# One block kernel: the loads of x put first, and the first group's early attention and h turned in another way

### What does this kernel compute?

```python
x = x + tanh(g_xattn) * attention(key=ctx, value=ctx, query=layernorm(x))   # sim = K Q^T / sqrt(128), softmax over keys
h = layernorm(x)
shared = relu(h @ up_w) ** 2 @ down_w                # 512 -> 1024 -> 512
latent = (h @ fc1_w) @ expert_w                      # 512 -> 256 -> 256
routed = (latent * sum(top_2(h @ gate_w))) @ fc2_w   # 256 -> 512
x = x + tanh(g_ffn) * (layernorm(shared + routed) * gamma + beta)
```

### What was edited?

The loads of x go ahead of both loads of context. In the front the second q is made, transposed and copied ahead of work on the first batch's scores. In `first_both` both q of batches 2 and 3, both scores and both attentions stand ahead of all but one of the `down` steps; their exponentials stay in the bank of the scores; `down` steps of the two batches alternate. Their h is written by `write_h`, loaded by `load_h_blocks`, turned by VectorE in `turn_h` and split from there, as in later groups; the two TensorE transposes are gone. The first group's `up` takes its twelve products of one column block as four hi by hi, four hi by lo and four lo by hi.

```diff
         def exp_at(n, b):
-            return tok_bank[:, b * TOK:(b + 1) * TOK] if is_second(n) else down_bank[b][:, 0:TOK]
-
-        turned_h_bank = [tok_bank, ctx_bank]
+            return down_bank[b][:, 0:TOK]
+
+        turned_h_bank = tok_bank
         turned_half_bank = [latT_bank, up_bank[1]]
...
             def load_h_blocks(n, b):
-                sp.wait_ge(h_written[b], 16 * (n - 1))
+                sp.wait_ge(h_written[b], 16 * n)
+                if n == 1:
+                    sp.wait_ge(lo_ready["down0"], lo_done("down0"))
                 for a in range(BLOCKS):
...
             load_x(0, 0)
+            load_x(0, 1)
             load_ctx(0, 0)
-            load_x(0, 1)
             load_ctx(0, 1)
...
                 load_ctx(2, b)
+            for b in range(PAIR):
+                write_h(1, b)
+                load_h_blocks(1, b)
             for b in range(PAIR):
...
             def transpose_h(n, b):
...
-
-                if b:
-                    pe.wait_ge(x1_ready, nth(n, b))
-                else:
-                    pe.wait_ge(qT_ready, nth(n, b) if is_first(n) else nth(n, b) + 1)
-                    if not is_first(n):
-                        pe.wait_ge(probs_lo_ready, nth_split(n, PAIR - 1))
-                transposed(turned_h_bank[b], normed[:, b, :], hT_made)
+                pe.wait_ge(qT_ready, nth(n, b))
+                transposed(turned_h_bank, normed[:, b, :], hT_made)
             def transpose_h_half(a):
...
+            def up_by_parts(j, c):
+
+                to, columns = up_of(j)[:, c * GT:(c + 1) * GT], slice(c * P, (c + 1) * P)
+                for k in range(KH):
+                    pe.matmul(to, up_hi[:, j, k, columns], hT_hi[:, k, :], start=k == 0, stop=False)
+                if j == 0 and c == 0:
+                    pe.wait_ge(hT_lo_ready, nth(0, PAIR - 1))
+                    pe.wait_ge(hT_lo_half_ready, 1)
+                for k in range(KH):
+                    pe.matmul(to, up_hi[:, j, k, columns], hT_lo[:, k, :], start=False, stop=False)
+                pe.wait_ge(lo_ready[f"up{j}"], lo_done(f"up{j}"))
+                for k in range(KH):
+                    mm = pe.matmul(to, up_lo[:, j, k, columns], hT_hi[:, k, :], start=False, stop=k == KH - 1)
+                return mm
+
             def up(g, j):
...
                 if j == 0 and is_first(g):
-                    pe.wait_ge(hT_lo_ready, nth(g, 0))
-                    pe.wait_ge(hT_lo_half_ready, 1)
+                    pe.wait_ge(hT_hi_ready, nth(g, PAIR - 1))
+                    pe.wait_ge(hT_hi_half_ready, 1)
                     pe.wait_ge(ctxT_ready, PAIR)
...
                 pe.wait_ge(hi_ready[f"up{j}"], 1)
+                if is_first(g):
+                    for c in range(PAIR):
+                        mm = up_by_parts(j, c)
+                    mm.then_inc(up_made, 1)
+                    return
                 pe.wait_ge(lo_ready[f"up{j}"], lo_done(f"up{j}"))
...
                     for ks in (range(0, KH // 2), range(KH // 2, KH)):
-                        if j == 0 and c == 0 and ks[0] and is_first(g):
-                            pe.wait_ge(hT_lo_ready, nth(g, PAIR - 1))
                         mm = product(up_of(j)[:, c * GT:(c + 1) * GT],
...
             def down(g, b, j):
-                if j == 0 and is_first(g):
-                    pe.wait_ge(exp_ready, nth(g, b) + PAIR)
-                elif j == 0 and not is_last(g):
+                if j == 0 and not is_last(g):
                     pe.wait_ge(probs_lo_ready, nth_split(g, b) + PAIR)
...
                 up(g, 0)
+                transpose_q(n, 0)
                 up(g, 1)
+                transpose_q(n, 1)
                 up(g, 2)
-                transpose_q(n, 0)
+                scores(n, 0)
+                scores(n, 1)
                 up(g, 3)
-                transpose_q(n, 1)
-                scores(n, 0)
+                attend(n, 0)
                 latent(g, 0)
-                scores(n, 1)
+                attend(n, 1)
                 down(g, 0, 0)
...
                 transpose_latent(g, 0)
+                down(g, 1, 0)
                 down(g, 0, 1)
-                attend(n, 0)
                 transpose_latent(g, 1)
+                down(g, 1, 1)
                 down(g, 0, 2)
-                attend(n, 1)
+                down(g, 1, 2)
                 down(g, 0, 3)
                 routed(g, 0)
-                down(g, 1, 0)
-                transpose_h(n, 0)
-                down(g, 1, 1)
-                transpose_h(n, 1)
-                down(g, 1, 2)
                 down(g, 1, 3)
...
             pe.wait_ge(ident_ready, 1)
+            transpose_q(0, 0)
             transpose_ctx(0, 0)
-            transpose_q(0, 0)
+            transpose_q(0, 1)
             transpose_ctx(0, 1)
...
             spread_gates()
-            transpose_q(0, 1)
+            scores(0, 1)
             transpose_expert()
             place_x(0)
-            scores(0, 1)
             attend(0, 0)
...
             def exponentials(n, b):
...
                 act.wait_ge(rstd_ready["x"], nth(n, b))
-                if is_second(n):
-
-                    act.wait_ge(qT_ready, nth(n, PAIR - 1))
-                    if b:
-                        act.wait_ge(probs_lo_ready, nth_split(n, b) - 1)
                 act.activation(exp_at(n, b), down_bank[b][:, 0:TOK], ACT.Exp, bias=neg_max[:, b, :], scale=rstd["x"][:, b, :],
...
                     act.wait_ge(lat_made, nth(n, b) - PAIR)
-                copied(hT_hi[:, :, tokens(b)], chunks(turned_h_bank[b]),
+                copied(hT_hi[:, :, tokens(b)], chunks(turned_h_bank),
                        hT_hi_ready)
...
             def shifted_q(n, b):
...
                 square(g, 0)
+                for b in range(PAIR):
+                    v_hi_part(n, b)
                 split_hi("down0")
-                v_hi_part(n, 0)
                 relu(g, 1)
...
                 split_hi("down1")
-                v_hi_part(n, 1)
                 relu(g, 2)
                 square(g, 2)
+                for b in range(PAIR):
+                    exponentials(n, b)
                 split_hi("down2")
                 relu(g, 3)
-                exponentials(n, 0)
                 square(g, 3)
                 scaled(g, 0)
-                exponentials(n, 1)
                 split_hi("down3")
+                latT_hi_part(g, 0)
                 scaled(g, 1)
-                latT_hi_part(g, 0)
+                scale_affine()
                 latT_hi_part(g, 1)
-                scale_affine()
                 for b in range(PAIR):
                     shifted_q(n + 1, b)
-                hT_hi_part(n, 0)
-                hT_hi_part(n, 1)
+                for b in range(PAIR):
+                    whole_hT_hi(n, b)
             def both(g):
...
             x_hi_part(0)
+            qT_part(0, 0)
             ctxT_part(0, 0)
-            qT_part(0, 0)
             x_hi_part(1)
...
             def turn_h(n, b):
                 def turned_is_free():
-                    if n == 2:
+                    if n == 1:
                         dve.wait_ge(lo_ready["down1"], lo_done("down1"))
...
                         dve.wait_ge(hT_lo_ready, nth(n, b) - PAIR)
-                turn_blocks(hT_whole[:, b, :, :], h_blocks[:, b, :, :], h_blocks_loaded[b], n - 1, n, b, hT_made, turned_is_free)
+                turn_blocks(hT_whole[:, b, :, :], h_blocks[:, b, :, :], h_blocks_loaded[b], n, n, b, hT_made, turned_is_free)
             def whole_hT_lo(n, b):
...
             def make_h(n, b):
...
                 x1, to = x1_whole(n, b), normed[:, b, :]
-                if is_first(n) or is_second(n):
+                if n < 2:
                     dve.wait_ge(qT_made, nth(n, b))
-                else:
-
-                    if n == 2:
-                        dve.wait_ge(hT_made, nth(n, b) - PAIR)
+                elif n == 2:
+                    dve.wait_ge(hT_made, nth(n, b) - PAIR)
+                if not is_first(n):
                     x1 = x1.rearrange("p (k a r) -> p k a r", k=KH, a=BLOCKS)
...
             def hT_lo_part(n, b):
                 dve.wait_ge(hT_hi_ready, nth(n, b))
-                rest(hT_lo[:, :, tokens(b)], chunks(turned_h_bank[b]),
+                rest(hT_lo[:, :, tokens(b)], chunks(turned_h_bank),
                      hT_hi[:, :, tokens(b)], hT_lo_ready)
...
             def make_h_half(a):
...
             def first_both():
                 g, n = 0, 1
-                make_q(n, 0)
+                square_lo_part(g, 0)
                 turn_ctx(n, 0)
-                square_lo_part(g, 0)
-                make_q(n, 1)
+                qT_part(n, 0)
                 turn_ctx(n, 1)
+                qT_part(n, 1)
                 square_lo_part(g, 1)
-                qT_part(n, 0)
                 shift_of_x(n + 1, 0)
+                score_max(n, 0)
+                score_max(n, 1)
                 square_lo_part(g, 2)
-                qT_part(n, 1)
```

(48 more changed lines are left out.)

### What did one profiled run look like?

One profiled execution on the slowest core, in us unless ns is written; L12 is line 12 of the kernel. 1 busy time (PEld: TensorE's weight loads), 2 busy tenths in 40 slices (PEclk: granted clock), 3 DMA queues, 4 the chain that ended last, 5 costly groups with the idle time before them and its releaser, 6 DMA issues.

```text
span 148.8 us, 2738 instructions
## 1 busy us (share of the span) xinstructions
PE 141.0 (95%) x916; PEld 127.0 (85%) x916; DVE 97.1 (65%) x237; ACT 67.1 (45%) x125; POOL 57.1 (38%) x67
## 2 busy tenths in 40 slices
PE   7998899999999999999999999999999999999960
PEld 7774599989788899999888999998788999988950
DVE  1878877958885795858866998588429722332523
ACT  5659699987451108744213068351221245640000
POOL 1238999999919804301163114314301100000101
PEclk9999999999999999999999999999999999999999
DMA  5999999937634521553356411113430131200202
GB/s 151 340 359 362 344 255 333 263 99 199 205 141 107 175 75 71 141 172 112 88 171 205 108 71 71 35 35 124 143 86 0 71 110 38 67 6 0 75 0 71
DMA packets 22769, 20.37 MB, mean 137 GB/s; under 512 B 5732, under 2 KB 17252, under 8 KB 22756
## 3 DMA queue, kind: packets, MB, share of 16 engines
q1 hardware_dynamic: 19348, 18.64, 40.2%
q10 hardware_dynamic: 2880, 1.05, 2.6%
q0 software_dynamic: 528, 0.52, 2.3%
HBM read 14.70 MB, written 4.98 MB: 132 GB/s over the span
## 4 chain that ended last, share of the span: by engine, by line
PE 81%; POOL 6%; DMA 5%; DVE 3%; ACT 1%; issue 1%; DVEq 0%
PE down_bank L509 12%; PE down_bank L511 12%; PE down_bank L510 12%; PE up_bank L511 6%; PE up_bank L510 6%; PE up_bank L509 6%; POOL up_lo L1434 6%; DMA fc_lo<-raw 5%; PE down_bank L546 4%; PE lat_bank L509 3%; PE lat_bank L510 3%; PE lat_bank L511 3%; PE up_bank L522 2%; PE latT_bank L511 1%; PE ctx_bank L516 1%; PE tok_bank L511 1%
## 5 line engine op out<-in xcount | busy, mean ns | idle before, releaser
L509 PE MATMUL up_bank<-hT_hi,up_hi 128*128 128x256 f32 x96 | 27.3, 284 | 0.4 <-DVE hT_lo L1062 0.4
L511 PE MATMUL up_bank<-hT_hi,up_lo 128*128 128x256 f32 x96 | 27.2, 283 | 0.0
L510 PE MATMUL up_bank<-hT_lo,up_hi 128*128 128x256 f32 x96 | 27.1, 283 | 0.0
L509 PE MATMUL down_bank<-down_hi,act_hi 128*128 128x512 f32 (+1 forms) x72 | 26.8, 372 | 0.0
L511 PE MATMUL down_bank<-down_hi,act_lo 128*128 128x512 f32 (+1 forms) x72 | 26.4, 366 | 0.0
L510 PE MATMUL down_bank<-down_lo,act_hi 128*128 128x512 f32 (+1 forms) x72 | 26.4, 366 | 0.0
L1444 POOL TENSOR_TENSOR rstd_y<-rstd_y,neg_half 128x1 f32<-128x1 f32 x8 | 4.4, 547 | 50.2 <-DVE rstd_y L1073 43.8
L1444 POOL TENSOR_TENSOR rstd_x<-rstd_x,neg_half 128x1 f32<-128x1 f32 x16 | 9.8, 639 | 27.0 <-DVE rstd_x L1073 17.9
L509 PEld LDWEIGHTS up_bank<-hT_hi,up_hi 128*128 128x128 f32 x96 | 18.4, 191 | 1.0 <-DVE hT_lo L1062 0.8
L510 PEld LDWEIGHTS up_bank<-hT_lo,up_hi 128*128 128x128 f32 x96 | 18.4, 191 | 0.2
L511 PEld LDWEIGHTS up_bank<-hT_hi,up_lo 128*128 128x128 f32 x96 | 18.4, 191 | 0.0
(11 more groups left out here) (182 smaller groups left out, 328.6 us busy)
## 6 DMA issues: line engine op xcount, KB each, us to landing
xs<-in_x_dram SPq DMA_DIRECT2D x8, 256.0 KB, 4.3
ctx<-in_ctx_dram SPq DMA_DIRECT2D x8, 256.0 KB, 3.3
raw<-in_L_ffn_up_w_dram SPq DMA_DIRECT2D x4, 512.0 KB, 7.6
raw<-in_L_ffn_down_w_dram SPq DMA_DIRECT2D x4, 512.0 KB, 6.5
out_dram<-xs SPq DMA_DIRECT2D x7, 256.0 KB, 2.0
raw<-in_L_ffn_fc_w_dram SPq DMA_DIRECT2D x2, 512.0 KB, 7.4
raw<-in_ctx_dram SPq DMA_DIRECT2D x16, 64.0 KB, 2.6
q_scratch<-raw SPq DMA_DIRECT2D x4, 256.0 KB, 2.3
```

Of the source, the lines that this page charges most:

```text
L509: pe.matmul(to, a_hi, b_hi, start=begins, stop=False)
L510: pe.matmul(to, a_hi, b_lo, start=False, stop=False)
L511: mm = pe.matmul(to, a_lo, b_hi, start=False, stop=ends)
```

### How fast was the old version?

| | |
|---|---|
| time, median of 3 runs (lowest, highest) | 152.6 us (150.9, 153.17) |
| the profiled execution's own time | 150.66 us |
| its span | 148.8 us |
| granted TensorE clock, share of full | 0.999 |
| TensorE busy | 141.0 us (95%) |
| VectorE busy | 97.1 us (65%) |
| ScalarE busy | 67.1 us (45%) |
| GpSimd busy | 57.1 us (38%) |
| write of q to memory, median from issue to landing | 2.3 us |

### What happened to the run time?

New time over old: 1.0237, so slower.

The changed kernel took 155.06 us (median of 6 runs, 154.05 to 156.03) against 151.25 us for the kernel before in the same comparison: 1.0237 of it, 95% interval 1.0171 to 1.0303. It is slower by 3.8 us, outside the range of 149.6 to 153.0. Ratios here leave disturbed executions out and medians do not; the profiled executions of two experiments, the old front and the longer warm-up, are disturbed ones, and only single waits, rates and starting times are read from them.

A forecast was written before the change was run, and what follows sets the result against it. The prediction took TensorE as the bound, busy 141.0 of 148.8 us. Gains of 0.9, 0.4 and 0.5 us, in sum 1.8, less two likely waits of 0.3 us each gave net 1.2 us, to 151.4 us, range 149.6 to 153.0.

The forecast's parts named there:

- Two waits are likely: First group: batch 2's attention waits perhaps 0.3 us for probabilities; the bank for batch 5's scores costs another 0.3 us.
- The front, 0.5 us gained: Front: both x loaded first and the second q's copy ahead of the score maximum gain an estimated 0.5 us.
- 0.9 us for the two transposes of h: First group: two transposes of h leave TensorE, 0.44 us each on the chain, a gain of 0.9 us.
- Hi by hi first, 0.4 us: First up product: hi by hi products first let TensorE work while h's remainder is subtracted, gaining about 0.4 us.
- 0.3 us for the bank of the next scores: VectorE does batch 0's output after h, so the bank for batch 5's scores frees late: 0.3 us lost.
- h's way through memory, the feared way to a slower kernel: h's round trip lands 3 us late, delaying the second group's up product and next scores; ends near 154 us.
- The estimates of 49 and 50.5: Second group's up product: h estimated ready near 49 us and needed near 50.5 us.
- put near 35 us: First group: the second attention ends near 35 us, before the sixteen down and routed steps.
- 1.8 us of gains: Sum of gains: 0.9 us for h's transposes, 0.4 for hi by hi first, 0.5 in the front.

### Why was the prediction wrong?

The main cause of the slower time is one wait. In the rebuilt first group TensorE transposes the second q behind the second up product, into the bank that still holds the first q, and VectorE, with 7.4 us of other work queued, copies that out only at 27.51 to 28.16 us. TensorE stands for 2.06 us, and in the profiled execution its clock then falls to 1.2 GHz for some 3.4 us. With that one transpose moved behind the third up product the kernel took 152.61 us, 1.0091 of the kernel before (1.0027 to 1.0154), where the changed kernel was at 155.06 us and 1.0237 (1.0171 to 1.0303). With the front's old order put back as well, it was at 1.0007 (0.9971 to 1.0042). So the one step is about 2.2 us of the 3.8 lost, and with both put back none of the forecast gains shows in the time.

The forecast was 1.2 us faster than 152.6 us, the median of three runs; in the comparison the kernel before took 151.25 us. Point by point:

- *"Two waits are likely", 0.3 us each: the step that failed.* The list of waits lacked the bank, whose wait of 2.06 us stood in the sum at nothing. I had asked whether each result would be there for the product that needs it, and not when the bank of each transpose would be free. Before, the same copy came at 28.30 and cost nothing, as the second q's transpose stood behind the fourth up product, at 30.21. Measured from the first up product, the change made TensorE ready for the transpose 5.3 us earlier and brought the copy forward by only 2.1 us, because both preparations of q (20.15 to 25.0 us) and two remainders of weights (25.00 to 26.27 us) still went ahead of it.
- *The clock: not in the sum.* With the same wait filled by needless products, the clock stayed up, and the stretch from the first up product to the second group's scores took 41.18 us instead of 42.66: 1.5 us for the clock. With the transpose moved it took 39.64: another 1.5 us for the wait, net of a new one of 0.27 us for probabilities. These are single profiles. The kernel with the wait filled took 153.82 us, and its ratio of 1.0165 (1.0088 to 1.0242) is not separated from the changed kernel's. The mean granted clock of single executions, which also counts the kernel's end where TensorE is idle, points the same way: 0.982 to 0.990 in all six of the changed kernel, against 0.991 to 1.000 in the three on which the ratio with the wait filled rests, 0.995 to 0.997 in the three with the transpose moved, and 0.992 to 1.000 in the three with the old front, the kernel in whose profile the clock did not fall.
- *The front, 0.5 us gained: wrong in sign.* The new front alone, on the kernel before, made it 1.0038 (1.0002 to 1.0074), some 0.6 us slower. The wait of 0.53 us for probabilities that it was to remove stayed, at 0.51 us. q now opens the front instead of context, and TensorE idles 0.77 to 1.03 us for it after the warm-up of seven. Between two kernels that both had the faster transposes and the hi by hi products first, the first up product came at 18.16 us behind the new front and at 17.37 behind the old one, 0.8 us. The 1.33 us by which the changed kernel's first up product came late in its profile also hold a front at half rate (transposes of 0.21 us instead of 0.11), which came in some executions and not in others, of either front.
- *0.9 us for the two transposes of h: taken out, and spent.* With the old front and the moved transpose the kernel was at 1.0007 (0.9971 to 1.0042). Its first up product came 0.83 us early, and the second group's scores no earlier than before (58.27 against 58.20 us): the attention of batch 2, now needed right behind the last up product, waited 1.3 us for probabilities. That wait had been put at 0.3 us.
- *Hi by hi first, 0.4 us: part of it.* In the changed kernel the first up product came 0.24 us behind the product before it instead of 0.77, but the fifth product then waited 0.29 us for h's remainder. That leaves about 0.25 us in this profile, and no run priced it by itself.
- *0.3 us for the bank of the next scores: 0.40 us*, about right. A further 0.7 us after the first group, 0.20 of it a wait for the latent's remainder, is not assigned.
- *h's way through memory, the feared way to a slower kernel: not what made it slower.* In the changed kernel h was split at 55.57 us and needed at 56.44. The estimates of 49 and 50.5 were both too early, and not only because all had slid: the second group already began at 52.44 us in the kernel before. The attention of batch 3, put near 35 us, ran at 39.95 to 40.80, and ten down and routed steps stood behind it, not sixteen. With the old front and the moved transpose, h was split at 52.20 us and the product that needs it started at 52.44, so the way through memory is near to being a limit there.

The first group's 2.66 us add up to within 0.1 us: 2.06 for the wait, 1.48 for the clock and 0.29 for h's remainder, less 0.88 for the two transposes and 0.34 for a wait for weights that went.

The forecast's sum was of the right kind for gains, but of 1.8 us of gains none survived in the time.

### What carries over to other kernels?

When a step of the engine that bounds the kernel is moved earlier, write down for it not only when its inputs are ready but who must empty its output bank, and where that copy stands in the other engine's queue; here TensorE came to the transpose 5.3 us earlier and the copy only 2.1 us. Work that is not yet needed (the preparation of q, statistics of a later x that waits for its load) must not stand in an in-order queue ahead of a copy or a score maximum on which the bounding engine waits. And an idle time of 2 us on TensorE should be priced with its clock: 2.06 us of wait came to 3.0 us of stretch here, net of a new wait of 0.27 us.

### What did the runs show of the hardware?

In the changed kernel the clock held 1.4 us beyond an idle 2.06 us and then fell from 2.4 to 1.2 GHz for 3.4 us. Behind an idle 2.29 us, with the longer warm-up, it fell as well; behind another idle 2.06 us, in the kernel with the old front, it did not. With the wait filled or taken away it did not fall there (1.00 granted). So one profile does not give this cost, and one profile without the fall does not prove the filling. The Trainium skill, "TensorE: Matmul & The Clock Gate", section on the HAM clock gate, says that the gate knows only two levels and that the number of slow matmuls at a kernel's start varies from run to run. The trace agrees: 0.50 and 1.00 in the stretches above, and front transposes at 0.21 us in one execution and 0.11 us in another of the same front.

The slow front shows only in the durations. The granted clock of the changed kernel stood at 1.00 from 5.45 to 8.9 us, while four transposes took 0.86 us from start to start (6.32 to 7.18), and 0.46 us with the filled wait (5.38 to 5.84).
